# Vision tower in one kernel: the order of the first stage's work, the grouping of its token products, and the operands of two bias products

### Which function is being tuned?

```python
def reference(x, cls_tok, ...):
    def _L0_tok_ref(x, W_main, b_main, W_sx, b_sx, W_sy, b_sy, ln_g, ln_b):   # P = 16, SHIFT = 8
        def proj(img, W, b):
            return jnp.einsum('bnf,of->bno', _patchify(img), W) + b           # 6 x 6 patches of 3*16*16
        main = proj(x, W_main, b_main)
        xl = proj(_shift2d(x, 0, -SHIFT), W_sx, b_sx)
        xr = proj(_shift2d(x, 0, SHIFT), W_sx, b_sx)
        yu = proj(_shift2d(x, -SHIFT, 0), W_sy, b_sy)
        yd = proj(_shift2d(x, SHIFT, 0), W_sy, b_sy)
        tok = jnp.concatenate([main, xl, xr, yu, yd], axis=-1)                # 64 + 4 * 16 columns
        mu = jnp.mean(tok, axis=-1, keepdims=True)
        var = jnp.mean(jnp.square(tok - mu), axis=-1, keepdims=True)
        return (tok - mu) * jax.lax.rsqrt(var + EPS) * ln_g + ln_b
    ...
    def _L1_ffn_ref(hidden_states, gate_w, w1, b1, w2, b2, sw1, sb1, sw2, sb2):   # E = 8, K = 2
        ...
        combine = jnp.zeros((T, E), xf.dtype).at[jnp.arange(T)[:, None], topk_i].add(topk_w)
        h1 = jax.nn.relu(jnp.einsum('th,ehf->tef', xf, w1) + b1)
        eo = jnp.einsum('tef,efh->teh', h1, w2) + b2
        y = jnp.einsum('te,teh->th', combine, eo)
        shared = jax.nn.relu(xf @ sw1 + sb1) @ sw2 + sb2
        return (y + shared).reshape(x.shape)
    h = _L0_tok_ref(x, ...)                                                   # x: (32, 3, 96, 96), h: (32, 36, 128)
    h = jnp.concatenate([jnp.broadcast_to(cls_tok, (h.shape[0], 1, h.shape[2])), h], axis=1)
    h = h + _L0_attn_ref(_layernorm(h, axis=-1), ...)     # relative attention, 8 heads of 16
    h = h + _L0_ffn_ref(_layernorm(h, axis=-1), ...)      # 8 LSTM experts, top 2; 32 steps over the images
    h = h + _L1_attn_ref(_layernorm(h, axis=-1), ...)     # 4 GRU threads with windowed attention
    h = h + _L1_ffn_ref(_layernorm(h, axis=-1), ...)
    return h
```

### What was edited?

In the front, TensorE transposes the patches of grid rows 0 and 1 ahead of the token weights, and the transposes of the attention weights come after grid row 2. VectorE's and ScalarE's programs follow that order. The products of a token tile are issued in turns over the four groups of 32 PSUM partitions, and no longer all of one group first; the bias product has 128 rows (ones in the first, zeros in the rest) in place of one. `measure(0)` and the factors of the first group of tiles come after all patches are taken. ScalarE makes the absolute sums between the last patches and the first square root, and the high halves between the steps of the queries; VectorE makes the scale after the first group's factors and two of the low halves between the queries. The residual scaling moves behind the priming of the attention scores. In the LSTM stage the bias lanes `mt` are stored by image and not by slot. In the expert stage `b2` gets `sb2` as a ninth row and zeros below, the combining weights get a ninth column of ones and zeros up to 128, and GpSimd's addition of `sb2` is gone.

The diff; unchanged lines are mostly left out, and so is the old place of `lower`, which moved up unchanged:

```diff
-        tbias = st.sb("tbias", [1, D])
-        ones = st.sb("ones", [1, P])
+        tbias = st.sb("tbias", [P, D])
+        ones = st.sb("ones", [P, P])
...
             at = 0
+            act.wait_ge(S["zero"], 2)
             for nm, w in (("L0_tok_b_main", 64), ("L0_tok_b_sx", 16), ("L0_tok_b_sx", 16), ("L0_tok_b_sy", 16), ("L0_tok_b_sy", 16)):
-                act.dma_start(tbias[:, at:at + w], a[nm].partition_broadcast(1)).then_inc(S["tbias"], 16)
+                act.dma_start(tbias[0:1, at:at + w], a[nm].partition_broadcast(1)).then_inc(S["tbias"], 16)
...
+            def high(k):
+                g0, g1, col = PARTS[k]
+                act.wait_ge(S["scale"], 4)
+                nc.scalar.activation(ew.hi[0][:, :, g0:g1, :], raw[:, 0, :, g0:g1, :], ACT.Copy, scale=scale[:, col:col + 1]).then_inc(S["whi"], 1)
+
             cut_patches(0)
             take_patches(0)
-            act.wait_ge(S["rwtp"], 1)
-            nc.scalar.copy(wt[:, 0:4, :].rearrange("p q m -> p (q m)"), ps[:, 6, :]).then_inc(S["rwt"], 1)
...
+            cut_patches(3)
+            act.wait_ge(S["rwtp"], 1)
+            nc.scalar.copy(wt[:, 0:4, :].rearrange("p q m -> p (q m)"), ps[:, 6, :]).then_inc(S["rwt"], 1)
             take_patches(2)
-            cut_patches(3)
...
+            absolute(0)
+            take_patches(4)
+            take_patches(5)
+            absolute(1)
             root(0)
-            take_patches(4)
             root2(0)
-            take_patches(5)
...
-            absolute(0)
+            high(0)
             root2(1)
-            absolute(1)
+            high(1)
...
+            high(2)
...
 
-            act.wait_ge(S["off2"], 4)
-            residual(range(0, TILES))
-            act.wait_ge(S["scale"], 4)
-            for g0, g1, col in PARTS:
-                nc.scalar.activation(ew.hi[0][:, :, g0:g1, :], raw[:, 0, :, g0:g1, :], ACT.Copy, scale=scale[:, col:col + 1]).then_inc(S["whi"], 1)
...
+            act.wait_ge(S["off2"], 4)
+            residual(range(0, TILES))
...
-            pe.wait_ge(S["ident"], 16)
-            pe.wait_ge(S["twx"], 3)
-            pe.wait_ge(S["tw"], 80)
-            for q in range(NQ):
-                last = nc.tensor.transpose(ps[:, 4 + q // 4, (q % 4) * P:(q % 4) * P + P], tw[:, q * P:(q + 1) * P], ident[:])
-            last.then_inc(S["twtp"], 1)
+            def token_weights():
+                pe.wait_ge(S["twx"], 3)
+                pe.wait_ge(S["tw"], 80)
+                for q in range(NQ):
+                    last = nc.tensor.transpose(ps[:, 4 + q // 4, (q % 4) * P:(q % 4) * P + P], tw[:, q * P:(q + 1) * P], ident[:])
+                last.then_inc(S["twtp"], 1)
...
+                near = []
...
-                    near = [(n, s + step) for n, (step, there) in enumerate(((1, j < GRID - 1), (-1, j > 0), (GRID, i < GRID - 1), (-GRID, i > 0))) if there]
-                    nc.tensor.matmul(ps[32 * k:32 * k + 32, SEL_BANK[m], at:at + D], grid[:, s, :], ident[:], start=False, stop=False, skip_group_check=True)
-                    for n, other in near:
-                        last = nc.tensor.matmul(ps[32 * k:32 * k + 32, SEL_BANK[m], at + 64:at + D], grid[:, other, :], sel[:, n, :], start=False, stop=(n == near[-1][0]), skip_group_check=True)
+                    near.append([(n, s + step) for n, (step, there) in enumerate(((1, j < GRID - 1), (-1, j > 0), (GRID, i < GRID - 1), (-GRID, i > 0))) if there])
+                for turn in range(-5, 0):
+                    for k in range(4):
+                        s, group = 4 * m + k, ps[32 * k:32 * k + 32, SEL_BANK[m], :]
+                        if turn == -len(near[k]) - 1:
+                            nc.tensor.matmul(group[:, at:at + D], grid[:, s, :], ident[:], start=False, stop=False, skip_group_check=True)
+                        elif turn >= -len(near[k]):
+                            n, other = near[k][turn]
+                            last = nc.tensor.matmul(group[:, at + 64:at + D], grid[:, other, :], sel[:, n, :], start=False, stop=(turn == -1), skip_group_check=True)
...
 
+            pe.wait_ge(S["ident"], 16)
             patches(0)
+            patches(1)
+            token_weights()
+            pe.wait_ge(S["twt"], 2)
+            project(0)
+            patches(2)
...
-            patches(1)
+            patches(3)
...
-            pe.wait_ge(S["twt"], 2)
-            project(0)
-            patches(2)
-            patches(3)
             project(1)
+            patches(4)
+            pe.wait_ge(S["tbias"], 80)
+            pe.wait_ge(S["zero"], 3)
+            pe.wait_ge(S["rexp"], 1)
             pe.wait_ge(S["grid"], 2)
-            pe.wait_ge(S["tbias"], 80)
-            pe.wait_ge(S["zero"], 2)
-            pe.wait_ge(S["rexp"], 1)
-            for m in range(0, 4):
-                tokens(m)
-            patches(4)
+            tokens(0)
+            tokens(1)
             patches(5)
+            tokens(2)
+            tokens(3)
...
-            nc.vector.memset(ones[:], 1.0).then_inc(S["zero"], 1)
+            nc.vector.memset(tbias[:], 0.0).then_inc(S["zero"], 1)
+            c.chain(S["v"], nc.vector.memset(ones[:], 0.0))
+            nc.vector.memset(ones[0:1, :], 1.0).then_inc(S["zero"], 1)
...
-            v.wait_ge(S["tw"], 80)
-            for k in range(2):
-                to, of = 8 * (1 - k), 8 * k
-                nc.vector.tensor_tensor(tw[64:96, :].rearrange("p (r e) -> p r e", e=PATCH)[:, :, to:to + 8], twx[64:96, :].rearrange("p (r e) -> p r e", e=PATCH)[:, :, of:of + 8],
-                                        emask[64:96, to:to + 8].unsqueeze(1).to_broadcast([32, 48, 8]), ALU.mult).then_inc(S["twx"], 1)
-            v.wait_ge(S["twtp"], 1)
-            nc.vector.tensor_copy(twt[:, 0:4, :].rearrange("p q m -> p (q m)"), ps[:, 4, 0:512]).then_inc(S["twt"], 1)
-            nc.vector.tensor_copy(twt[:, 4:6, :].rearrange("p q m -> p (q m)"), ps[:, 5, 0:256]).then_inc(S["twt"], 1)
+            def token_masks():
+                v.wait_ge(S["tw"], 80)
+                for k in range(2):
+                    to, of = 8 * (1 - k), 8 * k
+                    nc.vector.tensor_tensor(tw[64:96, :].rearrange("p (r e) -> p r e", e=PATCH)[:, :, to:to + 8], twx[64:96, :].rearrange("p (r e) -> p r e", e=PATCH)[:, :, of:of + 8],
+                                            emask[64:96, to:to + 8].unsqueeze(1).to_broadcast([32, 48, 8]), ALU.mult).then_inc(S["twx"], 1)
+
+            def token_weights():
+                v.wait_ge(S["twtp"], 1)
+                nc.vector.tensor_copy(twt[:, 0:4, :].rearrange("p q m -> p (q m)"), ps[:, 4, 0:512]).then_inc(S["twt"], 1)
+                nc.vector.tensor_copy(twt[:, 4:6, :].rearrange("p q m -> p (q m)"), ps[:, 5, 0:256]).then_inc(S["twt"], 1)
...
                 nc.vector.tensor_tensor(kexp[:, 4 * t0:4 * t1, :, :], ps[:, K_BANK[n], 0:s * IMGS].rearrange("p (t j) -> p t j", j=IMGS).unsqueeze(2).to_broadcast([P, s, HEADS, IMGS]),
                                         hmask.unsqueeze(1).unsqueeze(3).to_broadcast([P, s, HEADS, IMGS]), ALU.mult).then_inc(S["kx"], 1)
 
+            def lower(n, k):
+                g0, g1, col = PARTS[k]
+                v.wait_ge(S["whi_v"] if n else S["whi"], k + 1)
+                nc.vector.scalar_tensor_tensor(out=ew.lo[n][:, :, g0:g1, :].rearrange("p e g h -> p e (g h)"), in0=raw[:, n, :, g0:g1, :].rearrange("p e g h -> p e (g h)"),
+                                               scalar=scale[:, col + n:col + n + 1], in1=ew.hi[n][:, :, g0:g1, :].rearrange("p e g h -> p e (g h)"), op0=ALU.mult, op1=ALU.subtract).then_inc(S["wlo"], 1)
+
             cut_patches(0)
             take_patches(0)
+            cut_patches(1)
+            token_masks()
+            take_patches(1)
+            token_weights()
+            cut_patches(2)
+            cut_patches(3)
+            cells(0)
+            take_patches(2)
             v.wait_ge(S["rwtp"], 1)
             nc.vector.tensor_copy(wt[:, 4, :], ps[:, 7, 0:P]).then_inc(S["rwt"], 1)
-            cut_patches(1)
-            take_patches(1)
+            cut_patches(4)
+            take_patches(3)
+            cut_patches(5)
             v.wait_ge(S["rk"], 1)
             c.chain(S["v"], nc.vector.tensor_copy(rk[:], ps[:, 7, 128:128 + IMGS]))
             nc.vector.tensor_tensor(rexp[:], rk[:].unsqueeze(2).to_broadcast([P, IMGS, HEADS]), hmask.unsqueeze(1).to_broadcast([P, IMGS, HEADS]), ALU.mult).then_inc(S["rexp"], 1)
-            cut_patches(2)
-            cells(0)
-            take_patches(2)
-            cut_patches(3)
-            take_patches(3)
-            cut_patches(4)
-            cut_patches(5)
             cells(1)
+            take_patches(4)
+            take_patches(5)
             measure(0)
-            take_patches(4)
+            v.wait_ge(S["asum"], 2)
+            c.chain(S["asum_all"], nc.vector.tensor_tensor(asum[:, 3:4], asum[:, 0:1], asum[:, 1:2], ALU.add))
             normalise(0)
-            take_patches(5)
```

(63 more changed lines are left out.)

### What did one profiled run look like?

One profiled execution on the slowest core, in us unless ns is written; L12 is line 12 of the kernel. 1 busy time (PEld: TensorE's weight loads), 2 busy tenths in 40 slices (PEclk: granted clock), 3 DMA queues, 4 the chain that ended last, 5 costly groups with the idle time before them and its releaser, 6 DMA issues. The chain is left out here.

```text
span 688.3 us, 24929 instructions
## 1 busy us (share of the span) xinstructions
PE 576.5 (84%) x10766; PEld 502.1 (73%) x10766; DVE 485.2 (70%) x1409; ACT 395.9 (58%) x693; POOL 42.5 (6%) x49
## 2 busy tenths in 40 slices
PE   0886772863999999999999998689999998765996
PEld 0664551442999999999999866678988888763475
DVE  1324369776899988888888889566667765975566
ACT  1220377734878888888888621557776762652430
POOL 0000000004010000000000100031110110041000
PEclk9998976785899999999999999799999998985999
DMA  9800031030111111111111120200000000002000
GB/s 232 279 2 0 33 103 53 2 90 6 31 45 45 44 46 51 44 44 44 44 53 44 57 74 1 59 2 3 4 3 4 3 3 1 1 0 75 0 16 21
DMA packets 37292, 28.64 MB, mean 42 GB/s; under 512 B 3742, under 2 KB 34254, under 8 KB 37230
## 3 DMA queue, kind: packets, MB, share of 16 engines
q1 hardware_dynamic: 33508, 25.68, 12.7%
q10 hardware_dynamic: 3722, 2.10, 1.3%
HBM read 16.08 MB, written 1.96 MB: 26 GB/s over the span
## 5 line engine op out<-in xcount | busy, mean ns | idle before, releaser
L1177 PE MATMUL moe_ps<-moe_xm,expert_halves 128*128 128x74 f16 x3072 | 121.1, 201 | 10.9 <-DVE moe_xm L1332 10.8
L1177 PEld LDWEIGHTS moe_ps<-moe_xm,expert_halves 128*128 128x128 f16 x3072 | 114.1, 99 | 12.0 <-DVE moe_xm L1332 10.4
L1264 ACT ACTIVATE moe_gates<-moe_ps,expert_scale 128x1184 f32<-128x1184 f32 x64 | 79.9, 1248 | 17.2 <-PE moe_ps L1191 16.2
L1185 PE MATMUL moe_ps<-moe_state,expert_halves 128*128 128x74 f16 x1984 | 76.9, 196 | 0.0
L980 ACT COPY moe_ps<-expert_bias 128x1184 f32<-128x1184 f32 x64 | 73.4, 1148 | 2.1
L1185 PEld LDWEIGHTS moe_ps<-moe_state,expert_halves 128*128 128x128 f16 x1984 | 70.9, 97 | 0.0
L1341 DVE SCALAR_TENSOR_TENSOR moe_terms<-moe_gates 128x592 f32<-128x592 f32 x64 | 49.5, 773 | 6.6 <-ACT moe_gates L1264 2.1
L1191 PE MATMUL moe_ps<-moe_state,expert_halves 128*128 128x74 f16 x992 | 43.7, 196 | 0.0
L1350 DVE SCALAR_TENSOR_TENSOR moe_hf<-moe_gates 128x296 f32<-128x296 f32 x64 | 29.9, 467 | 14.5 <-ACT moe_gates L1272 14.5
L1650 PEld LDWEIGHTS thr_ps<-thr_h_hi,expert_halves 128*128 128x128 f16 x864 | 27.9, 96 | 15.3 <-DVE thr_h_hi L1917 15.2
L1650 PE MATMUL thr_ps<-thr_h_hi,expert_halves 128*128 128x32 f16 x864 | 32.9, 177 | 6.2 <-DVE thr_h_hi L1917 6.2
(11 more groups left out here) (384 smaller groups left out, 1322.3 us busy)
## 6 DMA issues: line engine op xcount, KB each, us to landing
hs<-moe_state SPq DMA_DIRECT2D x32, 148.0 KB, 2.2
moe_later<-moe_state SPq DMA_DIRECT2D x32, 148.0 KB, 2.2
front_region<-in_x_dram SPq DMA_DIRECT2D x6, 576.0 KB, 11.0
gates_f<-in_L_ffn_Wi_dram SPq DMA_DIRECT2D x1, 2048.0 KB, 19.0
gates_f<-in_L_ffn_Wh_dram SPq DMA_DIRECT2D x1, 2048.0 KB, 21.5
rel_pos_scores<-front_second SPq DMA_DIRECT2D x2, 528.0 KB, 3.0
front_second<-rel_pos_scores SPq DMA_DIRECT2D x8, 128.0 KB, 2.7
ffn_w<-in_L_ffn_w_dram ACTq DMA_DIRECT2D x2, 512.0 KB
```

What stands on the lines that cost most here:

```text
L1177: last = nc.tensor.matmul(dst, wgt[0][:, ex, q, :], rhs[k], start=False, stop=False, skip_group_check=True)
L1185: nc.tensor.matmul(dst, wgt[1][:, ex, q, :], state[:, 1 - s, 0, ex, :], start=False, stop=False, skip_group_check=True)
L1264: nc.scalar.activation(gates[:, g, :, 0:G, :].rearrange("p e q n -> p e (q n)"), ps[:, g * EG:(g + 1) * EG, 0:G * N], ACT.Tanh, scale=scal ...
```

### How fast was the old version?

| | |
|---|---|
| time, median of 3 runs | 690.71 us (689.01 to 690.8) |
| the profiled execution's own time | 690.13 us |
| its span in the profile | 688.3 us |
| mean granted TensorE clock | 0.923 |
| PE busy | 576.5 us (84%) |
| PEld busy | 502.1 us (73%) |
| DVE busy | 485.2 us (70%) |
| ACT busy | 395.9 us (58%) |
| POOL busy | 42.5 us (6%) |

### What did the forecast say?

The front was taken as an engine-to-engine chain headed by TensorE's in-order program until the last token tile. Savings 19 + 5 + 2.5 = 26.5 us, rounded down to 25.5, gave 665.2 us, range 658 to 675.

### Did it help?

The kernel now needs 4.1% less time.

| | before | after |
|---|---|---|
| time, median of 4 runs | 689.86 us (688.13 to 690.8) | 661.35 us (658.05 to 664.7) |
| ratio after / before | | 0.959, 95% interval 0.9532 to 0.9647 |
| span of the profiled execution | 688.3 us | 656.3 us |
| mean granted TensorE clock | 0.923 | 0.924 |
| PE busy | 576.5 us (84%) | 557.9 us (85%) |

The changed kernel is 28.5 us faster by the medians. The profiled execution of it is its fastest one (658.05 us), so the two traces lie 32.0 us apart. The traces of the experiments are of single executions too, so a difference between two traces can be some us larger or smaller than the one between the medians.

The account below looks back on a forecast made before the run.

Parts of the forecast that it names:

- Patches ahead of the token weights: Front, TensorE: both rows of patches move into the time before the weights land at 17.1 us; 7 us saved.
- The last projection: Front, TensorE: its 4.1 us wait for takes held up by VectorE's normalising and its slow 6.4 us shrink; 5 us saved.
- Token products in turn: Front's token tiles: products issued over column groups overlap, 1.0 to 1.2 us a tile from about 2.4; 11 us on nine.
- The waiting ahead of the late tiles: Front: VectorE waits for both absolute sums before normalising the first group, third projection's copy behind that; 4 us lost.
- Filling VectorE's gaps before the attention loop: Last token tile to attention loop, 42 us with VectorE busy about 33: low halves moved into its gaps save 5 us.
- The LSTM stage's bias lanes: LSTM stage: bias product, 584 ns for 256 columns read with a stride, gains perhaps 1.5 us with wide rows contiguous.
- The experts' bias product: Expert stage: the experts' bias gives 1 us more, which no profile row showed.

### Why was the prediction right, and where its terms were off?

**The main cause.** The kernel became 28.5 us faster (689.86 to 661.35 us) because the first stage, a chain of hand-overs in which TensorE's in-order program sets the pace until the last token tile, reaches the attention loop at 89.9 in place of 119.7 us of the span; that is 29.8 of the 32.0 us between the two traces. Three parts of it were undone one at a time. With the token products issued group by group again the kernel took 667.32 us, with the token weights ahead of the patches 667.97 us, and with the absolute sums and weight halves in their old places 665.29 us: 6.0, 6.6 and 3.9 us. A fourth part, the wide bias products, cost 8.6 us when both were narrowed again (669.99 us). Together that is 25.1 us of the 28.5. Against the kernel before as it was measured beside each of them (689.36 or 691.33 us) the four are 6.5, 5.2, 4.4 and 9.1 us, which shows how far such a difference can be trusted. The four need not add up: the medians of four runs spread by some us, and parts may share a gain through the clock. Of the 8.6 us of the bias products 4.4 lie in the expert stage by the traces; the rest lies in the front, for whose wide bias product the prediction had no term. Not undone alone were the places of the attention weights' transposes, of the last patches among the token tiles, and of the first group's measuring.

**Patches ahead of the token weights: right, 7 us.** The forecast was that two rows of patches would fill the time before the weights land at about 17 us. The first projection started 7.1 us earlier (20.1 in place of 27.2 us), and with the weights put first again it started at 27.2 us once more and the last tile's statistics came 7.0 us later. About 1 us of that is not the order's: the weights landed later in that execution, and TensorE began with them at 18.47 us and not at 17.44 us.

**The last projection: right, 6.4 us where 5 was forecast.** The forecast was that its wait of 4.1 us for copies out of PSUM, and its length of 6.4 us, would both shrink. Now it follows the token tiles without a wait and takes 4.14 us at a granted clock of 1.00. No run put this part back alone, so this is read from the two traces.

**Token products in turn: right in mechanism, the saving less than forecast in the changed kernel.** The forecast was 1.0 to 1.2 us a tile in place of 2.4 us, 11 us on nine tiles. Put into the kernel before alone, it saved 9.6 us, and its five late tiles took 6.10 in place of 11.70 us with the same 185 records at the same clock. In the changed kernel taking it away moved the last tile's statistics by 10.4 us in the traces, but the end by only 6.0 us in the medians. Why the end moved less stays open. Part of the gap is that the traces compare the slowest execution of one kernel with the fastest of the other. Part may be TensorE's clock: behind the tiles issued group by group it was granted at 1.00, and behind those issued in turn at 1.00 in one execution of this front and at 0.82 in another, which reached the attention loop only 7.4 us ahead of the kernel with the old order, where the first was 11.1 us ahead. Two traces are too few to call that shown. The Trainium skill says the same of the mechanism (TensorE: Matmul & The Clock Gate, section "Why this matters for your kernels"): products whose outputs start at different multiples of 32 PSUM partitions land in different column groups and run concurrently. It measures 2.38 times for three of them with 512 columns each; the traces here agree that they overlap, with 1.9 times (11.70 to 6.10 us) for whole tiles of four groups, bias product included.

**The waiting ahead of the late tiles: the right size, but only part of it is the sums'.** The forecast charged 4 us, since VectorE waits for both absolute sums before it normalises the first group and copies the third projection behind that. The copy came late, and TensorE stood idle for 2.80 us ahead of the late tiles where it had stood for 0.65 us. Then the engine's clock fell: the first two tiles behind the pause took 1.84 and 2.10 in place of 1.2 us. Together that is 3.7 us more than before. But VectorE waited only 0.65 us for the sums, and 0.27 us for the square root behind them on ScalarE. With the sums in their old places the pause was still 1.63 us, no tile was slow, and the last tile's statistics came 2.2 us earlier. So the sums cost about 2.2 us. The rest is put down to the normalising of the first group, which stands ahead of that copy and took VectorE 4.25 us (43.06 to 47.31 us); no run moved it alone.

**Filling VectorE's gaps before the attention loop: right, 8.0 us in the traces where 5 was forecast.** The stretch went from 41.9 to 33.9 us while VectorE's work in it stayed (32.68 and 31.54 us): two of the six low halves are made between the queries, and VectorE waits 1.55 in place of 3.30 us for the second group's square root, which stood behind a sum of 3.6 us on ScalarE. With sums and halves in their old places the stretch was 41.4 us. The old order gives back 2.2 us in front of it, so the attention loop came 5.3 us later in the trace, and the end 3.9 us later by the medians. Part of the 8.0 is luck: another execution of the same front took 36.4 us there. Its first eight position products took 3.55 and not 1.99 us, at a granted clock of 0.82 in place of 1.00.

**The LSTM stage's bias lanes: the step that failed.** The forecast was a gain of 1.5 us. The twelve products did fall, from 584 to 294 ns for 256 columns, 2.6 us in all (eight times 0.29 us, and 0.075 us in each of the four narrow ones). But storing the lanes by image makes ScalarE scatter each row in steps of 74 bytes (37 slots of two bytes): its three casts took 5.24 us where they took 1.31 us. They stand in the middle of the last LSTM step. So the last tanh and the first masks came 2.1 and 2.3 us later, counted from the last state products, and TensorE waited 1.15 us on a cast where it had not waited and 1.49 us on masks where it had waited 0.29 us. The stretch from the last state product to the thread stage took 52.8 to 53.0 us in three traces and 54.5 us in two, in which the clock fell behind that wait, in place of 52.2 to 52.5 us. With the old layout put back the kernel took 660.49 us, 0.9 us less than the changed one and not clear of noise. So the gain of 1.5 us did not come; that the layout costs 0.3 us or more is what the traces show, and the times do not decide it. The forecast priced the reader of the new layout and not its writer.

**The experts' bias product: mis-sized, 3.5 us where 1 was forecast.** Ten base products read over eight rows had their weights loaded only when the product ahead had ended (TensorE's weight load stood idle 3.9 us in front of them, in eight gaps). Over 128 rows the load goes under that product. With both bias products read over few rows again, nine of them in the expert stage and nothing else changed there, that stage took 59.2 us in place of 54.8 us, and the 3.9 us of idle were back, so the removal of GpSimd's addition brought nothing of this. The Trainium skill says that the number of rows has no part in a weight load's timing (TensorE: Matmul & The Clock Gate, section "Step-by-step: what each phase is for"). The load's own duration bears that out, 182 ns over eight rows and 190 ns over 128. When the load could start did depend on the rows here (0.76 us of idle ahead of it over nine rows, 0.24 us over 128), and there the measurement decides.

**The sum.** 26.5 us were forecast and 25.5 taken; 28.5 came. By the traces the last token tile ended 21.8 us earlier where 19 were forecast, and the stretch behind it gave 8.0 where 5 were. The experts' bias gave 2.5 us more than forecast, and the lanes about 2 us less. That the total came out close owes something to luck: the misses partly cancel, the front's wide bias product was worth up to some 4 us that no term held, and executions of the changed kernel differ by 6.6 us among themselves.

### What carries over to other kernels?

In a chain of in-order engines, find the first wait that one engine's program could have filled with work whose data had already landed, and move it there; here 7 us of waiting for weights came back whole. Issue products with 32-column weights in turn over the four column groups, and give a product with a few rows zero rows up to 128 where it stands between full ones. When a layout is changed for the reader, read the writer's row as well: 0.29 us saved in each of the wide reads cost 3.9 us in three scattered writes.

### What did the runs show of the hardware?

- One row or 128 rows made little difference to a token tile at full clock: five late tiles with one-row biases took 6.10 us, 1.2 us each, and wide ones took 1.2 us each too. Behind a pause the traces differ. After a pause of 2.64 us, tiles with one-row biases stayed at the lower level (1.2 GHz, granted clock 0.50) for all five tiles, 2.15 us each. With 128 rows and a pause of 2.80 us the clock was down for parts of the first two or three tiles and then came back, in the three traces that have this pause. With 128 rows and a pause of 1.63 us none was slow. The front's product was not narrowed alone and there is one trace of it, so it is not shown that the rows, and not chance, kept the clock down; the four times of that kernel agree within 1.6 us (669.33 to 670.94 us), about 4.2 us above what its expert stage explains.
- Executions of one program differ: the changed kernel spreads over 6.6 us (658.05 to 664.7 us). Two traces of the same front differ by 3.7 us at the first score, of which 2.5 us lie in the stretch behind the last tile; there the granted clock was 1.00 and 0.94 in one for the first 10 us, and 0.82 and 0.79 in the other.
- TensorE's clock fell behind short waits in some executions and not in others: behind the same wait of 1.49 us in the LSTM stage it was granted at 0.57 and 0.60 for 4 us in two traces and at 1.00 in three. The stretch that holds it took 54.5 us in the two and 52.8 to 53.0 us in the three.
- A weight load over eight or nine rows did not start under a product over 128 rows, and the full-row load behind it waited for it in turn (start to start 0.41 us for the pair, where full-row pairs take 0.22 us).
- ScalarE's cast of 48x512 values from PSUM to bf16 took 0.57 us in rows and 2.4 to 2.7 us in steps of 74 bytes.
